# Feed-forward loop of a transformer block: VectorE takes the inner layer and the attended factors ahead of normalising z3 and the context

**Profiler page.** How to read it: one execution, slowest core, us unless ns; L and a number is a source line. 1 busy time by engine, 2 the same in 40 slices (tenths; PEclk the granted TensorE clock), 3 DMA queues, 4 the chain that set the end, 5 groups by cost and what they waited for, 6 DMA issues and landing times. The chain is left out here.

```text
span 3262.0 us, 86316 instructions
## 1 busy us (share of the span) xinstructions
PE 3016.0 (92%) x32716; PEld 2152.8 (66%) x32716; DVE 2426.4 (74%) x4971; ACT 2022.1 (62%) x3683; POOL 1539.5 (47%) x1843
## 2 busy tenths in 40 slices
PE   4999999999999399999998399999999999999995
PEld 3666666666666278888887356666666666666664
DVE  3998999998998488888887366666666666666653
ACT  3888888888888166666665045555555555555553
POOL 4777777777777266666664022222222222222211
PEclk9999999999999699999999599999999999999996
DMA  1011111111110112112221200000000000000000
GB/s 52 31 41 35 35 34 35 35 41 35 34 35 21 55 55 61 61 61 61 61 62 50 76 26 24 31 31 31 31 31 31 31 31 24 31 31 23 18 16 27
DMA packets 93277, 125.07 MB, mean 38 GB/s; under 512 B 33186, under 2 KB 43202, under 8 KB 92482
## 3 DMA queue, kind: packets, MB, share of 16 engines
q1 hardware_dynamic: 92866, 119.56, 11.4%
HBM read 69.19 MB, written 50.33 MB: 37 GB/s over the span
## 5 line engine op out<-in xcount | busy, mean ns | idle before, releaser
L569 ACT ACTIVATE a_e<-a_scores_ps,a_score_mul 128x1024 f32<-128x1024 f32 x512 | 575.3, 1124 | 138.5 <-PE a_scores_ps L400 138.5
L681 DVE TENSOR_TENSOR a_p<-a_e,a_spread_ps 128x1024 uint8<-128x1024 f32 x512 | 597.5, 1209 | 83.1 <-PE a_spread_ps L427 83.1
L757 POOL TENSOR_TENSOR a_folded<-a_e 128x512 f32<-128x512 f32 x384 | 480.9, 1274 | 77.6 <-DVE a_z L669 53.1
L1739 ACT ACTIVATE ff_gate<-ff_g_ps,ff_bias_g 128x512 f32<-128x512 f32 x256 | 175.8, 687 | 428.5 <-PE ff_g_ps L242 426.2
L1798 DVE SCALAR_TENSOR_TENSOR ff_u<-ff_a_ps,ff_bias_a,ff_gate 128x512 f32<-128x512 f32 x256 | 191.2, 747 | 333.9 <-PE ff_a_ps L242 238.8
L1090 ACT ACTIVATE a_e<-a_scores_ps,a_score_mul 128x512 f32<-128x512 f32 x320 | 215.2, 693 | 164.9 <-PE a_scores_ps L1003 164.8
L242 PE MATMUL ff_out_ps<-ff_w_hi,ff_u_hi 128*128 128x256 f16 x1024 | 280.3, 274 | 0.0
L242 PE MATMUL ff_out_ps<-ff_w_lo,ff_u_hi 128*128 128x256 f16 x1024 | 280.1, 274 | 0.0
L242 PE MATMUL ff_out_ps<-ff_w_hi,ff_u_lo 128*128 128x256 f16 x1024 | 280.1, 274 | 0.0
L2040 POOL TENSOR_TENSOR ff_rstd<-ff_var_eps,l_half_power 128x4 f32<-128x4 f32 x32 | 32.3, 1010 | 440.4 <-DVE ff_var_eps L1784 440.4
L1204 DVE TENSOR_TENSOR a_p<-a_e,a_spread_ps 128x512 uint8<-128x512 f32 x320 | 214.0, 687 | 24.1 <-PE a_spread_ps L1024 23.9
(11 more groups left out here) (318 smaller groups left out, 8505.6 us busy)
## 6 DMA issues: line engine op xcount, KB each, us to landing
a_xs<-x_dram SPq DMA_DIRECT2D x64, 256.0 KB, 2.7
x<-a_y SPq DMA_DIRECT2D x64, 256.0 KB, 2.5
a_x_ring<-x SPq DMA_DIRECT2D x64, 256.0 KB, 2.7
x<-a_x_ring SPq DMA_DIRECT2D x64, 256.0 KB, 2.8
ff_x<-x SPq DMA_DIRECT2D x32, 512.0 KB, 3.7
out_dram<-ff_z_wide SPq DMA_DIRECT2D x32, 512.0 KB, 2.8
a_ctx<-ctx_turned_dram SPq DMA_DIRECT2D x64, 77.0 KB, 2.6
ff_ctx<-ctx_dram SPq DMA_DIRECT2D x32, 154.0 KB
```

Source lines behind the costliest of these rows:

```text
L569: nc.scalar.activation(e[:, j % 2, u], scores_ps, ACT.Exp, scale=score_mul[:, 0:1]).then_inc(s["exp_out"], 1)
L681: nc.vector.tensor_tensor(p_bytes[u], e[:, j % 2, u], spread_ps[u % 2][:].unsqueeze(2).to_broadcast([P, HU, TT, N]), ALU.mult).then_inc(s[ ...
L757: nc.gpsimd.tensor_tensor(folded[:, u], e[:, j % 2, u, :, 0], e[:, j % 2, u, :, 1], ALU.add).then_inc(s["fold_out"], 1)
L1739: nc.scalar.activation(gate[:, f % 2], g_ps[f % 2][:], ACT.Gelu, bias=bias_g[:, f:f + 1], scale=1.0 / (SZ * SW)).then_inc(s["gate_out"], 1)
```

**Timings so far.**

| what | value |
|---|---|
| time, median of 3 runs | 3266.82 us (3263.96 to 3267.72) |
| the profiled execution: its time, its span | 3263.96 us, 3262.0 us |
| TensorE busy, whole span | 3016.0 us, 92% |
| VectorE busy, whole span | 2426.4 us, 74% |
| ScalarE, GpSimd busy | 2022.1 us (62%), 1539.5 us (47%) |
| TensorE busy, 2500 to 3150 us (in the loop) | 647.0 of 650 us |
| VectorE busy in the same stretch | 432.8 of 650 us |
| granted clock in 31 stretches of 40 us from 1980 us | 1.00 in most; 0.96 or 0.97 in seven of them |
| from one step's `rstd3` to the next, at a full clock | 2303.99 to 2345.45 us: 41.46 us |
| the two steps after it, the clock halved once in them | 2345.45 to 2429.64 us: 84.19 us |

**Task.**

```python
h3 = _ln(x, ln3_g, ln3_b)
a, g = jnp.split(h3 @ ff_w1 + ff_b1, 2, axis=-1)
x = a * gelu(g) @ ff_w2 + ff_b2 + x              # 64 x 256 x 256
...
norm_X = _layernorm(ctx, norm1_w, norm1_b)       # 64 x 77 x 256
norm_F_L = _layernorm(x, norm2_w, norm2_b)
attended = _attention(norm_F_L, norm_X, norm_X, scale)
h = gelu(attended @ fc1_w.T + fc1_b)             # inner layer, 4 wide
cross_attended = h @ fc2_w.T + fc2_b
norm_cross = _layernorm(cross_attended, norm3_w, norm3_b)
self_attended = _attention(norm_cross, norm_cross, norm_cross, scale)
return norm_F_L + gamma2 * (cross_attended + gamma1 * self_attended)
```

**Change tried.** In part 0 of a step, VectorE's `normalise3(t - 2)` moves from ahead of `hidden_of(t - 3)` and `attended_of(t - 4)` to behind them. Nothing else changes.

```diff
@@ -1950,12 +1950,12 @@
                             if f > 0:
                                 low(t, f - 1)
                         if f == 0:
-                            if near:
-                                normalise3(t - 2)
                             if mid:
                                 hidden_of(t - 3)
                             if far:
                                 attended_of(t - 4)
+                            if near:
+                                normalise3(t - 2)
                         if f == 1:
                             if mid:
                                 variance4(t - 3)
```

**Outcome.** Run time went down by 0.62%.

| | before | after |
|---|---|---|
| time, median (range) | 3267.27 us (3263.96 to 3268.09), 4 runs | 3246.06 us (3243.59 to 3246.45), 4 runs |
| ratio, 95% interval | | 0.9938 (0.9924 to 0.9952) |
| the profiled execution's span | 3262.0 us | 3244.2 us |
| from one step's `rstd3` to the next, full clock | 41.46 us | 41.04 or 41.05 us |
| of the 27 steps from 2011 (after: 2016) us on, those in which the clock halves | 7 | 1 |

The kernel is 21.2 us faster. These are two lines of the page after: the busy time by engine, and the chain of work that ended last, by engine. Before, TensorE was 28% of that chain, "issue" 7%, and DVE and POOL 4% each.

The account below looks back on a forecast made before the run. The prediction took TensorE to bound the full steps, with a 0.41 us gap in each of 20. It summed 3266.8 - 8 (gap) - 5 (drain) - 2 (fewer clock halvings) = 3252 us, range 3243 to 3260 us.

Parts of the forecast that it names:

- What bounded the loop: Full steps: TensorE sets the time, busy 647 of 650 us, losing about 0.41 us at the transposes of the attended factors.
- What TensorE waited for: At `turn_h5`: only VectorE's last attended factor; moved ahead, factors wait only for `attended` and finish 1.7 us before TensorE needs them.
- How many steps pay: Full steps: 20 steps with a listed wait each win 0.41 us, 8 us in all.
- The clock: TensorE's clock halves briefly in seven steps or so, costing 1.27 us each; 2 us allowed for fewer halvings.
- The way to the other side: Loop: TensorE never idle, clock halves every full step, 25 us more less 5 us, about 3287 us; slower had chance 0.06.
- Nothing new on TensorE: Full steps: normalising ends near 2349.7, just when the next product's matmuls are done, so TensorE should get no new wait.
- The drain: Last steps: factors come about 3 us sooner in the two that still normalise; 5 us gained after later waits.

**Why the prediction was right, and where its steps were off.**

**What bounded the loop.** The prediction said that TensorE sets the time and that it loses about 0.41 us in a full step at its four transposes of the attended factors (the values that VectorE makes in `attended_of`). That held: with the change these transposes start 0.22 us behind the matmul before them in place of 0.63 us, a full step is 41.04 us in place of 41.46 us, and TensorE is busy for 650 of 650 us where it was for 647. The main cause of the 21.2 us is that this gap is gone: 27 steps, each 0.415 us shorter, are 11.2 us, and TensorE's granted clock, which in the shorter steps halved less often (a drop to 1.2 GHz for about 3 us), gave 7.3 us more. The listed wait of 0.26 us was too small, because the end of a pipelined matmul is modelled; the starts gave the true loss. The Trainium skill, page Perfetto Trace Analysis, section Identifying the Most-Contended Engine, warns that TensorE's busy share is no good measure of how close it is to the roofline, as pipelined instructions look smaller in a trace. In this trace 99.5% busy still hid 1% of the loop.

**What TensorE waited for: a step that missed.** The prediction said that it waits for the last attended factor alone, and that the factors, moved ahead, wait only for `attended` (sixteen small matmuls on TensorE, 128x8 each, 1.93 us in all at a full clock). By the program the transposes also wait for the inner layer of the next pair (`hidden_of`, on VectorE), as they write into the PSUM bank that it reads, and the inner layer for its part waits for this step's `attended`. With the attended factors alone moved ahead the kernel took 3264.7 us against 3266.55 us before, and the trace names the inner layer as what TensorE waits for. With the inner layer alone moved ahead it took 3280.25 us, as the normalising then also waits for `attended` and the factors end 0.48 us later. The change moves both, which is why the forecast came out in spite of this. That was luck: by the prediction's account the factors alone would have brought the same gain in the full steps. The factors end 1.3 us before they are wanted, not 1.7 us, mostly as the inner layer goes ahead of them.

**How many steps pay: mis-sized.** The prediction counted 20 steps, those in which the trace lists a wait, and 8 us. It left out the steps in which the clock halves, since there the gap is hidden; with the change only one of the 27 steps halves, so all 27 pay 0.415 us, 11.2 us, when the clock is counted apart. For the 20 steps by themselves 8 us was right (8.3 us), and the other 10.1 us of the loop is then owed to the fewer halvings.

**The clock: mis-sized.** It was given 2 us for fewer halvings; they give 7.3 us, seven in the 27 steps before and one after, and by the other way of counting 10.1 us. This is the largest miss of the sum. The way to the other side, that a TensorE without a gap would halve in every step, didn't come about. An idle gap isn't needed for a halving: the changed kernel with 0.44 us of repeated transposes in each step, and no gap, took 3270.66 us and halved nine times, none of them at the added transposes. So a part of the gain hangs on the length of the step and not on the gap. Kernels with steps of 41.42 to 41.48 us halved 6, 7 and 9 times, one with 41.94 us 10 times, and two with 41.04 us once each. These counts are of one profiled execution each; that they are typical is borne out only by the times, which for the changed kernel lie within 2.9 us in four executions and for the kernel before within 7 us in twenty. The Trainium skill, page TensorE: Matmul & The Clock Gate, section What's actually happening, has a monitor that sets the clock by how busy TensorE has been, and that runs free of the kernel's start. By that a loop would meet it at another phase from step to step, and the length of a step would decide how often a light stretch of it is hit. The place of all 34 halvings, within 3.3 us of the start of the small matmuls of `attended`, agrees. Whether these small matmuls are the light stretch wasn't tried, and why just these lengths halve often or seldom stays open.

**Nothing new on TensorE.** That held: TensorE waits nowhere in the full steps. The prediction had the normalising end just as the next product's matmuls are done; it ends 0.5 us later than they do (2307.89 against 2307.39 us), and VectorE starts that product 0.37 us later in the step than before, but nothing on TensorE waits for it. With only the context's normalising moved behind, so that the factors end 0.65 us sooner than before in place of 1.45 us, the full steps are as short, 41.04 us, and the kernel takes 3251.3 us. More lead than the gap is worth nothing there.

**The drain (the last steps, in which no new pair enters): 5 us forecast, 3.8 us measured.** The waits for the factor fell from 11.2 to 5.3 us in all, from 4.4 to 1.4 or 1.5 us in the two steps that still normalise, by the 3 us each that were forecast. The first of the two steps became 3.6 us shorter (28.19 to 24.59 us). The second of these gains was mostly given back: from its transposes to those of the next step it took 21.00 us before and 23.68 us after. Of these 2.7 us, 0.8 us lie between the result's matmuls and the transposes of `z3`; the rest is behind them, where TensorE ran its small matmuls at 1.2 GHz (granted clock 0.50 from 3192 to 3216 us), 3.56 us for those of `attended`. Before, the granted clock was 0.92 from 3225 to 3229 us, and they took 2.84 us. Before:

```profile
3211.47 0.59 PE L1610 MATMUL ff_small_ps<-l_ident,ff_h_stage 128*128 128x128 f16 x4 [4.44 <-DVE ff_h_stage L1931]
...
3228.23 2.84 PE L1601 MATMUL ff_small_ps<-ff_u,ff_probs_t 128*128 128x8 f32 x16
3232.47 0.58 PE L1610 MATMUL ff_small_ps<-l_ident,ff_h_stage 128*128 128x128 f16 x4 [1.41 <-DVE ff_h_stage L1931]
```

And after:

```profile
3190.90 0.58 PE L1610 MATMUL ff_small_ps<-l_ident,ff_h_stage 128*128 128x128 f16 x4 [1.44 <-DVE ff_h_stage L1931]
...
3209.61 3.56 PE L1601 MATMUL ff_small_ps<-ff_u,ff_probs_t 128*128 128x8 f32 x16
3214.58 0.58 PE L1610 MATMUL ff_small_ps<-l_ident,ff_h_stage 128*128 128x128 f16 x4 [1.40 <-DVE ff_h_stage L1931]
```

The terms of the prediction, 8, 5 and 2 us, stand against 11.2, 3.8 and 7.3 us in the profiled executions, 22.4 us in all: 15 us forecast, 21.2 us measured in the medians.

**What to carry to other kernels.**

When the saturated engine shows a small wait that comes back in each step, measure it between starts, list everything that its instruction waits for in the program (buffer reuse too, not only its operand), and move all of their producers ahead of work that is wanted later; one of two moves may bring nothing or cost time. A lead longer than the gap brings no more in the full steps, but it can in the drain, where the wait is longer. Before an order of work is credited with a gain, compare how often the granted clock dropped in both traces: in this loop the drops cost 7.3 us less when a step became 0.4 us shorter.

**What the runs showed of the hardware that was not expected.**

TensorE's granted clock fell from 2.4 to 1.2 GHz for about 3 us at a time in a loop in which TensorE was never idle: nine times in 27 steps of 41.48 us, once in 27 steps of 41.04 us. A 128x512 matmul is then issued every 0.43 us in place of 0.22 us, and a halving costs 1.7 us where nothing hides it. In all six profiled executions the place in the full steps was the same, within 3.3 us of the start of the 128x8 matmuls.
